# Second layer of a four-layer graph network on one core: 280 sorted columns instead of 224, loop bodies of 6 gathered groups and 16 tiles, six buffers of picked columns, transposes and in-degrees spread over 50 half steps

## The chip, the cores and the metric

The kernel runs on one core of one Trainium2 chip. The metric is the device time of one execution in microseconds (us). A profiled execution also has a span, from its first to its last instruction.

The engines are named as the profile names them: PE (TensorE, matrix multiply; PEld is its weight load), DVE (VectorE), ACT (ScalarE), POOL (GpSimd, which here mostly issues indirect DMAs) and SP (SyncE, which issues plain DMAs). Each runs its own queue in order; they meet only at semaphores. `wait_ge(s, n)` holds a queue until semaphore `s` has reached `n`; `.then_inc(s, 1)` raises it when the instruction has finished.

## The reference, cut to what matters

There are 3125 nodes with 48 features and 100000 edges (`src`, `dst`, type 0 to 7, weight), sorted by `dst`. Many more edges point to low node numbers than to high ones, since `dst` is 3125 times the square of a uniform number. Four layers each take `h = relu(layernorm(x))` and add their result to `x`. The change concerns the second:

```
h1  = relu(einsum('ni,rij->nrj', h, weight1) + bias1)    # 8 relations r
h2  = einsum('nrj,rjo->nro', h1, weight2)
msg = h2[src, rel_type] * norm                            # one row of 48 per edge
agg = segment_sum(msg, dst, num_segments=3125)
x   = x + relu(agg + bias2)
```

The first and third layers multiply by the adjacency matrix (dst by src, counts of edges, here 3200x3200 in fp16); the fourth runs an MLP over all edges.

## The kernel before, in words

**Columns.** The edges lie in SBUF as 784 columns of 128 edges, in the order of `dst`.

**Adjacency loop (lines 1447 to 1483 on DVE, 806 to 832 on PE, 1157 to 1178 on ACT).** 392 steps build the adjacency matrix. In each step DVE writes two wide one-hots (L1453), every second step a further one (L1456); PE multiplies them; ACT stores the result. Beside its first 8 x 28 steps (`HOOKED`), `between(at)` on each engine hangs the counting sort of the next paragraph at fixed step numbers.

**Counting sort.** The first `SC` = 224 columns (the low `dst`, where edges are dense) are sorted by bucket: 25 pieces of 125 source nodes, times the two halves of the 8 relations, so 50 buckets, two to a pair. POOL works out the bucket code `QH` and the record of each edge (lines 619 to 649). DVE writes an indicator for each bucket twice (`buckets`), PE counts with it (`totals`), then, from step 96, ranks with it (`rank`, three matmuls for each bucket); ACT copies the rank out of PSUM (L1155), and POOL multiplies it with the indicator and adds it up (L668, L669). When all 25 pairs are done POOL scatters the records, one indirect DMA (L679) for each of the 224 columns, into a table in HBM, in which each bucket begins at a new tile of 128 edges. Rows of it come back in `BACK` (L683), and DVE takes from them the node window of each tile (`sorted_rows`, L1578 to L1592), during the matrix products of layer 2, after their fifth chunk.

**Layer 2, the table.** PE, ACT and DVE work out `h2` for all nodes and relations and SP writes it to HBM, as `msg_table` (L497). Then DVE unpacks the sorted rows (L1612 to L1632), clears the accumulator (L1634) and raises `s_most1`, for which PE, SP and the first index copies wait.

**Layer 2, the loop (`body1`).** It handles the edges in two ways at once.

- A *group* is four unsorted columns. ACT copies their indices (L1210), POOL gathers them from `msg_table` with four indirect DMAs (L697) into `GM`, one of four slots. DVE writes weighted one-hots of the target node (`one_hot1`, L1654), 64 wide (`WU`), PE multiplies (`segments`, L940), and DVE adds the 48x64 result to the accumulator at the window of the group (`add1`, L1674).
- A *tile* is one sorted column. SP loads 125 table rows of its bucket (`TB`, L518) and, for four tiles at a time, the source numbers, broadcast over all partitions (`RROW`, L513). DVE makes a one-hot of the source from `RROW`, 512 wide for four tiles (L1645), and a mask of the relation (L1646, L1648); PE picks the rows (`tile_gather`, L955); ACT applies the mask, four narrow instructions for each tile (`pick`, L1218), into `TMP1`, two slots; DVE sums over the relations (L1662) and writes a one-hot of the target (L1663), 128 wide (`WT`); PE multiplies (`tile_segment`, L948) and DVE adds (`tile_add`, L1682).

There are 140 groups and 280 tiles: 35 bodies of four groups and eight tiles. In step k of a body DVE handles the one-hots of group k, the messages of step k-1, the group add of k-1 and the tile adds of k-2. The first 32 groups (`PEEL`) are written out, and beside the first 28 of them run the 52 chunks that transpose the adjacency matrix back for layer 3 (`transpose_pairs` on PE, L842 and L845; `lower_blocks` on ACT, L1184; `upper_blocks` on DVE, L1487; one pair of PSUM banks), about two to a group. The in-degrees (L852) follow in the last four of the 32. After them comes a short computation of coefficients on DVE, ACT and PE (L1737 to L1743, L994), then a rolled loop over the other 27 bodies, and `finish1`.

If a group or a tile covers more target nodes than its window, everything is run again with the windows shifted (`most1 // WT` extra passes). For the inputs used here the widest group covers 33 nodes more than its first (window 64 before, 48 after) and the widest tile 113 (window 128 before) and 142 (window 144 after), as worked out from the inputs of the reference: there is one pass in both kernels.

## Time and profile before

| what | value |
|---|---|
| median of 3 runs | 2859.29 us (2855.02 to 2860.81) |
| the profiled execution's own time | 2867.34 us |
| its span | 2865.6 us |
| mean granted TensorE clock | 0.880 |
| PE busy | 2278.8 us (80%) |
| DVE busy | 1852.4 us (65%) |
| POOL busy | 1637.7 us (57%) |
| ACT busy | 977.6 us (34%) |

A busy share is a mean over stages that have different limits. The stages in the span are: up to 66 us the preparation, to 375 the adjacency loop, to 541 its first transposes and layer 1, to 617 the table of layer 2, to 1362 the loop of layer 2, to 1810 layer 3, and from 1850 on the loop of layer 4. The granted clock is a share of the highest level, 2.4 GHz; 0.5 is 1.2 GHz.

### The profile page before, as it was taken

The page shows a single profiled execution, that of the slowest core. Times are in us where ns is not written, and L with a number is a line of the kernel's source. Part 1 is how long each engine was busy: PE and PEld are TensorE (multiplying, and loading weights), DVE is VectorE, ACT ScalarE, POOL GpSimd, SP SyncE. Part 2 cuts the span into 40 slices and gives each one's busy share as a digit, 9 for nine tenths or more (in the row PEclk, how much of TensorE's full clock was granted, in tenths as well). Part 3 has the DMA queues.
Part 4 walks back from the last instruction along what each step waited for, and adds up shares of the span by engine and source line. Part 5 has one row for each costly group of instructions (what it writes and reads, how often), then busy time and mean ns, then how long its engine had stood idle before and what let it go on. Part 6 is the DMA issues. An engine that isn't in the chain of part 4 may idle for free.

```text
span 2865.6 us, 68312 instructions
## 1 busy us (share of the span) xinstructions
PE 2278.8 (80%) x18737; PEld 1572.1 (55%) x18738; DVE 1852.4 (65%) x6335; ACT 977.6 (34%) x2660; POOL 1637.7 (57%) x1717
## 2 busy tenths in 40 slices
PE   2888899866676666666699999798888888888887
PEld 2433479655564444444699999544444444444443
DVE  7999975356756666666766666655555555555555
ACT  2655770125533333333000000244444444444442
POOL 6245777636667777776000000277777777777773
PEclk9999998859966665565799999699999999999997
DMA  1000000122223333332000000233333333333322
GB/s 38 1 1 10 1 3 3 44 60 62 67 61 73 70 70 73 70 70 60 13 2 3 2 2 2 36 53 53 51 52 52 52 52 51 52 52 52 51 53 31
DMA packets 249340, 115.06 MB, mean 40 GB/s; under 512 B 154019, under 2 KB 248059, under 8 KB 249184
## 3 DMA queue, kind: packets, MB, share of 16 engines
q1 hardware_dynamic: 198768, 79.14, 11.6%
q0 software_dynamic: 50416, 33.72, 8.6%
q8 instruction: 112, 1.84, 0.3%
q14 instruction: 44, 0.36, 0.0%
HBM read 104.79 MB, written 7.92 MB: 39 GB/s over the span
## 4 chain that ended last, share of the span: by engine, by line
POOL 24%; PE 21%; issue 19%; DMA 3%; DVE 2%; ACT 1%; POOLq 0%; DVEq 0%; ACTq 0%
POOL adj L723 17%; PE psum L875 12%; POOL scr L697 7%; DMA scr<-msg_table,scr 2%; PE psum L870 2%; PE psum L940 1%; DMA adj<-node_table,adj 1%; PE psum L955 1%; PE psum L1059 1%; PE psum L1069 1%; PE psum L1075 1%; PE psum L1053 1%; PE psum L1062 1%; PE psum L948 1%; PE psum L1037 1%
## 5 line engine op out<-in xcount | busy, mean ns | idle before, releaser
L723 POOL DMA_INDIRECT adj<-node_table,adj x784 | 753.1, 961 | 722.7 <-issue 702.0
L697 POOL DMA_INDIRECT scr<-msg_table,scr x560 | 537.6, 960 | 224.7 <-issue 157.4
L875 PE MATMUL psum<-scr,adj 128*128 128x144 bf16 x6600 | 414.5, 226 | 0.0
L875 PEld LDWEIGHTS psum<-scr,adj 128*128 128x128 f16 x6600 | 412.9, 98 | 0.0
L1218 ACT ACTIVATE scr<-psum,side 128x48 f32<-128x48 f32 x1120 | 233.4, 317 | 142.5 <-PE psum L955 103.4
L1883 DVE CAST adj<-psum 128x192 bf16<-128x192 f32 x196 | 70.1, 358 | 314.1 <-PE psum L1075 312.2
L940 PE MATMUL psum<-scr 128*48 128x64 f32 x1120 | 127.4, 282 | 165.3 <-DMA scr<-msg_table,scr 88.9
L1453 DVE TENSOR_SCALAR scr<-iota_all,scr 128x250 f16<-128x250 f16 (+1 forms) x784 | 240.6, 371 | 0.2 <-DVE scr L1423 0.2
L1166 ACT ACTIVATE adj<-psum 128x250 f32 (+1 forms) x392 | 181.5, 487 | 132.7 <-PE psum L820 128.4
L813 PE MATMUL psum<-scr 128*128 128x250 f16 (+1 forms) x784 | 188.3, 326 | 45.4 <-DVE scr L1456 20.9
L1053 PE MATMUL psum<-ident,adj 128*64 128x128 f32 x784 | 118.6, 274 | 131.2 <-issue 65.8
L1059 PE MATMUL psum<-adj 64*128 64x512 f32 x392 | 221.9, 646 | 0.8 <-ACT adj L1306 0.8
L1319 ACT ACTIVATE adj<-psum,adj 128x512 f32<-128x512 f32 x196 | 134.7, 687 | 255.0 <-PE psum L1069 248.6
L940 PEld LDWEIGHTS psum<-scr 128*48 128x48 f32 x1120 | 108.5, 172 | 200.0 <-issue 199.1
L1312 ACT ACTIVATE adj<-psum,adj 128x512 f32<-128x512 f32 x196 | 134.8, 688 | 227.2 <-PE psum L1062 227.2
L1069 PE MATMUL psum<-adj 128*128 128x512 f32 x392 | 211.7, 622 | 0.1
L955 PE MATMUL psum<-scr 125*128 125x192 f32 x560 | 195.2, 493 | 11.6 <-DVE scr L1645 7.6
L1075 PE MATMUL psum<-adj 128*128 128x48 f32 x1568 | 196.6, 269 | 0.8 <-ACT adj L1319 0.8
L1075 PEld LDWEIGHTS psum<-adj 128*128 128x128 f32 x1568 | 193.2, 194 | 2.8 <-ACT adj L1319 2.4
L1053 PEld LDWEIGHTS psum<-ident,adj 128*64 128x64 f32 x784 | 71.9, 111 | 220.8 <-issue 219.3
L679 POOL DMA_INDIRECT rec_table<-rel_b,idx_msg x140 | 140.3, 1002 | 45.9 <-issue 45.0
L1062 PE MATMUL psum<-adj 128*128 128x512 bf16 x588 | 162.2, 385 | 0.0
(363 smaller groups left out, 3817.3 us busy)
## 6 DMA issues: line engine op xcount, KB each, us to landing
scr<-msg_table SPq DMA_DIRECT2D x280, 93.8 KB
adj<-rel_rows SPq DMA_DIRECT2D x196, 128.0 KB
adj<-node_table,adj POOLq DMA_INDIRECT x784
scr<-msg_table,scr POOLq DMA_INDIRECT x560
scr<-src_rows SPq DMA_DIRECT2D x70, 128.0 KB
adj<-in_edge_attr_dram SPq DMA_DIRECT2D x390, 16.0 KB
msg_table<-scr SPq DMA_DIRECT2D x25, 192.0 KB, 1.9
rec_table<-rel_b,idx_msg POOLq DMA_INDIRECT x140
```

The costliest lines, as they stand in the source:

```text
L697: pool.indirect_dma_start(out=GM[:, k, t * D:(t + 1) * D], out_offset=None, in_=msg_table, in_offset=bass.IndirectOffsetOnAxis(ap=IDX[:, k ...
L723: pool.indirect_dma_start(out=G3[:, k, t, 0:D], out_offset=None, in_=node_table, in_offset=bass.IndirectOffsetOnAxis(ap=IDX3[:, k, t:t + 1 ...
L875: last = nc.tensor.matmul(psum[:, 3 + (b - 1) % 5, (m - m0) * PART:(m - m0 + 1) * PART], lhsT=adj_blk[:, q, m, :], rhs=parts[:, q, :, :], ...
L940: last = nc.tensor.matmul(psum[0:D, USEG[k % 2], 0:WU], lhsT=GM[:, k, t * D:(t + 1) * D], rhs=OH1[:, k % 2, t, :], start=(t == 0), stop=(t ...
L955: nc.tensor.matmul(psum[:, 6 + t % 2, 0:RG * D], lhsT=OHT1[0:QB, t * P:(t + 1) * P], rhs=TB[0:QB, t, :], start=True, stop=True).then_inc(s ...
L1053: last = nc.tensor.transpose(psum[0:64, 4, t * P:(t + 1) * P], G3[:, k, t, :], ident[:, :])
L1059: nc.tensor.matmul(psum[:, k % 2, :], lhsT=W1AC[0:64, :], rhs=GT[0:64, k % 2, :], start=True, stop=False)
L1062: last = nc.tensor.matmul(psum[:, k % 2, :], lhsT=PD[:, bass.ds(window * (3 * HID) + c * HID, HID)], rhs=OHT[:, k % 2, :], start=False, st ...
L1069: nc.tensor.matmul(psum[:, 2 + k % 2, :], lhsT=W2M, rhs=R1[:, k % 2, :], start=True, stop=True).then_inc(s_z2, 1)
L1075: last = nc.tensor.matmul(psum[:, 5, t * D:(t + 1) * D], lhsT=R2[:, k % 2, t * P:(t + 1) * P], rhs=W3M, start=True, stop=True)
L1218: last = nc.scalar.activation(TMP1[:, u, r * D:(r + 1) * D], psum[:, 6 + u, r * D:(r + 1) * D], ACT.Copy, scale=MG[:, s, t, r:r + 1])
L1453: last = vec.tensor_scalar(OHQ[:, (2 * k + t) % RING, 0:NT * WINS[k % 2]], iota_win[k % 2], code_c[:, cut(i * UNR + (k % 2 * NH + k // 2 * ...
```

## The change

- `SC` goes from 224 to 280 sorted columns. There are then 126 groups (504 gathers and not 560) and 336 tiles (and not 280), in 21 bodies of six groups and 16 tiles: `HALVES` gives 3, 3, 2, 3, 3, 2 tiles for the six steps of a body. There are 280 scatters.
- `WU` goes from 64 to 48, `WT` from 128 to 144.
- The slots of `GM` go from four to three; those of `TMP1` from two to six, those of the tile messages and their one-hots (`WG`, `OHD`) from four to six.
- The one-hot of the source is made for two tiles at a time, 256 wide, 8 a body. `RROW` keeps one buffer, reloaded every four tiles.
- `PEEL` goes from 32 to 54 steps: 50 of them carry the 52 chunks of transposes, about one each; in-degrees run as soon as their row is complete, up to two rows in every second step.
- The sort: its elementwise work goes from POOL to DVE (and two copies to ACT). The rank needs no mask: the diagonal of `TRI` holds 49152, so the right bucket's entry is the highest, and DVE takes a maximum over PSUM (`highest`, 128 x 560, 25 times). It starts earlier: buckets at step 4 instead of 20, ranks at 76 instead of 94 and every second step instead of every fifth, done at step 131; `HOOKED` goes from 8 to 5.
- Before the loop of layer 2, `s_most1` is raised ahead of the wait for the table and of the clearing of the accumulator, and PE's release for the first index copies (`s_seg`) no longer waits for `s_most1`. DVE's unpacking no longer waits for the table.

```diff
-SC = 224
-SH = SC // 2
+SC = 280
+NPART = 4
+SH = SC // NPART
 QB = N // NT
 RG = 4
 NBK = NT * (8 // RG)
 ST = SC + NBK + 6
 SG = ST // 4
 UG = (NC - SC) // 4
-BODY = UG // 4
+BODY = UG // 6
+HALVES = (3, 3, 2, 3, 3, 2)
+EARLIER = (0, 3, 6, 8, 11, 14)
 PADC = ST - SC
 NCX = NC + PADC
 PAIRB = -(-NBK // 2)
-WU, WT = 64, 128
-SROWS = [(0, 94), (94, 187), (187, ST)]
-HOOKED = 8
-RSTEP = 5
+WU, WT = 48, 144
...
+            def highest(j):
+
+                dve.wait_ge(s_rank, j + 1)
+                found = psum[:, 2 * (j % 2):2 * (j % 2) + 2, 0:SC]
+                if j == 0:
+                    dve.wait_ge(s_hilo, 2)
+                    vec.tensor_copy(RANK, found).then_inc(s_max, 1)
+                else:
+                    dve.wait_ge(s_max, j)
+                    vec.tensor_tensor(RANK, RANK, found, ALU.max).then_inc(s_max, 1)
+
...
+            def records():
+
+                dve.wait_ge(s_dstcol, 1)
+                V.do(vec.scalar_tensor_tensor(DCOL, SRCC, 1.0 - P * REL, DCOL, ALU.mult, ALU.add))
+                V.do(vec.scalar_tensor_tensor(DCOL, MSGC, float(P), DCOL, ALU.mult, ALU.add))
+                dve.wait_ge(s_save, 16)
+                dve.wait_ge(s_rec, 1)
+                for c0, c1, frec in FREC:
+                    vec.scalar_tensor_tensor(frec[:, :, 0], RANK[:, 0, c0:c1], -float(QB), DCOL[:, c0:c1], ALU.mult, ALU.add).then_inc(s_frec, 1)
+
...
+            dve.wait_ge(s_isave, 16)
+            dve.sem_inc(s_most1, 1)
+            dve.sem_inc(s_goht, 1)
+            for s in (s_acc, s_gacc, s_gw):
+                dve.sem_inc(s, 2)
+            dve.wait_ge(s_tab[0], 16 * ((NT + 1) // 2))
+            dve.wait_ge(s_tab[1], 16 * (NT // 2))
...
             pe.wait_ge(s_h2c, NT)
+            pe.sem_inc(s_seg, 3)
             pe.wait_ge(s_most1, 1)
-            pe.sem_inc(s_seg, 4)
             pe.sem_inc(s_gg, 4)
...
+            def tile_one_hots(p, n, pair):
 
                 dve.wait_ge(s_rb, n * 16 + 16)
-                dve.wait_ge(s_gg, n * 4 + 4)
-                vec.tensor_scalar(OHT1, RROW, iota_p[:, 0:1], None, ALU.is_equal).then_inc(s_goht, 1)
+                dve.wait_ge(s_gg, pair * 2 + 2)
+                vec.tensor_scalar(OHT1[:, p * 2 * P:(p + 1) * 2 * P], RROW[:, p * 2 * P:(p + 1) * 2 * P], iota_p[:, 0:1], None, ALU.is_equal).then_inc(s_goht, 1)
+
...
+            def tile_messages(k, c, e, begun):
+
                 if begun:
-                    dve.wait_ge(s_gseg, e - 3)
-                vec.tensor_reduce(WG[:, 2 * v + u, :], TMP1[:, u, :].rearrange("p (r f) -> p f r", f=D), AX.X, ALU.add)
-                vec.tensor_scalar(OHD[:, 2 * v + u, :], iota_256[:, 0:P], rel_b[:, cut(c, 1)], None, ALU.is_equal).then_inc(s_gw, 1)
+                    dve.wait_ge(s_gseg, e - HALVES[(k - 1) % 6])
+                for i in range(HALVES[k]):
+                    dve.wait_ge(s_gtmp, e + (i + 3))
+                    vec.tensor_reduce(WG[3 * (k % 2) + i], TMP1[3 * (k % 2) + i].rearrange("p (r f) -> p f r", f=D), AX.X, ALU.add)
+                    vec.tensor_scalar(OHD[3 * (k % 2) + i], iota_256[:, 0:WT], rel_b[:, cut(c + i, 1)], None, ALU.is_equal).then_inc(s_gw, 1)
...
+            def tile_adds(k, regs, g, e):
+
+                for i in range(HALVES[k]):
+                    dve.wait_ge(s_gacc, e + (i + 2))
+                    at = window_of(regs[i], WT)
+                    vec.tensor_tensor(at, at, psum[0:D, TSEG[k % 2], WT * i:WT * i + WT], ALU.add).then_inc(s_gacc, 1)
...
+                for k in range(6):
+                    if k % 3 == 0:
+                        dve.load(gbase, base_all[0:1, cut(i * 16 + k // 3 * 8, 8)])
                     if extra:
-                        extra(b * 4 + k, 0)
-                    if k % 2 == 0:
-                        tile_one_hot(k // 2, c + 2 * k, n + k // 2, None)
+                        extra(b * 6 + k, 0)
+                    for t in range(EARLIER[k] + EARLIER[k] % 2, EARLIER[k] + HALVES[k], 2):
+                        tile_one_hots(t // 2 % 2, n + t // 4, pair + t // 2)
+                        if t % 4 == 0:
+                            tile_masks(t // 4 % 2, c + t, n + t // 4)
                     one_hot1(k, d + (ST + 4 * k), g + k)
                     if not (first and k == 0):
-                        for u in range(2):
-                            tile_message((k + 1) % 2, u, c + (2 * k - 2 + u), e + (2 * k - 2 + u), not (first and k < 3 and isinstance(b, int)))
+                        before = EARLIER[k - 1] - (16 if k == 0 else 0)
+                        tile_messages((k - 1) % 6, c + before, e + before, begun or not first or k > 2)
                         if extra:
-                            extra(b * 4 + k, 1)
-                        add1((k - 1) % 4, ubase[k], g + (k - 1), e + (2 * k - 4) if not (first and k < 2) else e)
...
                     if not (first and k < 2):
-                        for u in range(2):
-                            tile_segment(k % 2, u, e + (2 * k - 4 + u))
+                        tile_segments((k - 2) % 6, e + (EARLIER[k - 2] - (16 if k < 2 else 0)), not (first and k < 4 and isinstance(b, int)))
                     if not (first and k == 0):
-                        segments((k - 1) % 4, g + (k - 1), used + (64 if k else 0))
+                        segments((k - 1) % 6, g + (k - 1), used + (64 * ((k - 1) // 3 + 1)), COUNTED[b * 6 + k] if extra else ())
                     if extra:
-                        extra(b * 4 + k, 1)
-                    for u in range(2):
-                        tile_gather(2 * (k % 2) + u, n + k // 2, e + (2 * k + u), tused + (k // 2 * 16 + 16))
+                        extra(b * 6 + k, 1)
+                    for t in range(EARLIER[k], EARLIER[k] + HALVES[k]):
+                        tile_gather(t % 4, pair + t // 2, e + t, tused + (t // 4 * 16 + 16))
...
+            def pick(slot, u, t, s, n, e, free):
 
                 act.wait_ge(s_gg, e + 5)
                 act.wait_ge(s_gmask, n + 1)
-                act.wait_ge(s_gw, e + 1)
+                if free is not None:
+                    act.wait_ge(s_gw, free + 3)
                 for r in range(RG):
```

## Rows read from the trace of the kernel before

**Rows 1.** Stretches of the layer 2 loop: start:end, us, busy PE, PEld, DVE, ACT, POOL, clock, DMA share, GB/s

```profile
617.00:825.00 208.00, 137.10 (x1756) 118.66 (x1754) 129.27 (x464) 95.67 (x341) 134.94 (x141) 0.82 0.27 61
825.00:1361.00 536.00, 353.94 (x1729) 256.69 (x1728) 349.06 (x1349) 197.68 (x968) 402.71 (x419) 0.63 0.31 70
```

**Rows 2.** POOL in time: start us, us, engine line op, idle before

```profile
839.20 1.20 POOL L697 DMA_INDIRECT scr<-msg_table,scr  x1 [0.30 <-issue]
```

**Rows 3.** Waits from 617 to 825 us: total, times, longest

```profile
PE psum L842 <- ACT adj L1184: 59.0, 48, 1.7
```

**Rows 4.** DVE in time, one body from 822.65 to 839.08 us

```profile
822.65 0.49 DVE L1645 TENSOR_SCALAR scr<-scr,iota_p 128x512 f32<-128x512 bf16 x1 [2.90 <-issue]
...
823.62 1.21 DVE L1654 TENSOR_SCALAR scr<-iota,rel_b,norm_c 128x64 f32<-128x64 f16 x4
824.51 0.47 DVE L1662 TENSOR_REDUCE idx_src<-scr 128x48 f32<-128x192 f32 x1
...
825.67 0.21 DVE L1674 TENSOR_TENSOR scr<-scr,psum 48x64 f32 x1
826.04 0.28 DVE L1682 TENSOR_TENSOR scr<-scr,psum 48x128 f32 x1 [0.16 <-DVE scr L1674]
826.57 0.28 DVE L1682 TENSOR_TENSOR scr<-scr,psum 48x128 f32 x1 [0.25 <-PE psum L948]
826.77 0.97 DVE L1654 TENSOR_SCALAR scr<-iota,rel_b,norm_c 128x64 f32<-128x64 f16 x4
...
839.08 0.49 DVE L1645 TENSOR_SCALAR scr<-scr,iota_p 128x512 f32<-128x512 bf16 x1 [1.62 <-issue]
```

**Rows 5.** DVE in time, adjacency loop: with a bucket pair, and without

```profile
102.11 0.42 DVE L1456 TENSOR_TENSOR scr<-scr 128x512 f16<-128x512 f16 x1
...
103.59 0.42 DVE L1456 TENSOR_TENSOR scr<-scr 128x512 f16<-128x512 f16 x1
...
301.17 0.41 DVE L1456 TENSOR_TENSOR scr<-scr 128x512 f16<-128x512 f16 x1
...
302.44 0.42 DVE L1456 TENSOR_TENSOR scr<-scr 128x512 f16<-128x512 f16 x1
```

**Rows 6.** DVE in time, four wide one-hots beside POOL's rank work

```profile
221.32 2.71 DVE L1453 TENSOR_SCALAR scr<-iota_all,scr 128x450 f16<-128x450 f16 x4
```

**Rows 7.** POOL in time, the rank work of the same moment

```profile
221.20 1.09 POOL L668 TENSOR_TENSOR x<-x 128x448 f32<-128x448 f32 x1 [2.38 <-ACT x L1155]
```

**Rows 8.** DVE in time, around the loop of layer 2

```profile
582.71 0.21 DVE L1578 TENSOR_SCALAR scr<-rel_b 94x128 f32<-94x128 f32 x1
...
611.55 0.73 DVE L1632 TENSOR_TENSOR rel_b<-rel_b,psum 128x560 f32<-128x560 f32 x1
...
620.52 0.49 DVE L1645 TENSOR_SCALAR scr<-scr,iota_p 128x512 f32<-128x512 bf16 x1 [2.06 <-DMA scr<-src_rows]
...
816.86 1.60 DVE L1738 TENSOR_TENSOR small<-small 1x1 f32<-1x1 f32 x9 [2.79 <-ACT small L1247]
...
1361.71 0.28 DVE L1682 TENSOR_TENSOR scr<-scr,psum 48x128 f32 x1 [0.25 <-DVE scr L1682]
```

**Rows 9.** POOL by line: count, ns min/median/max, first to last start us

```profile
L679 POOL DMA_INDIRECT rec_table<-rel_b,idx_msg x140: 967/972/1793, 266.3 to 450.6; - x140
L679 POOL DMA_INDIRECT rec_table<-scr,idx_msg x84: 967/971/1967, 451.9 to 560.5; - x84
...
L697 POOL DMA_INDIRECT scr<-msg_table,scr x560: 949/955/1195, 617.1 to 1354.3; - x187
```

**Rows 10.** DVE by line: count, busy us and mean ns, idle before

```profile
L1487 DVE COPY adj<-psum 128x1024 f16<-128x1024 f16 (+3 forms) x104 | 58.2, 572 | 50.4 <-PE psum L845 48.4 <-issue 0.8 <-PE psum L842 0.3
```

**Rows 11.** PE in time, one group and two tiles of the rolled loop

```profile
1150.42 1.06 PE L940 MATMUL psum<-scr 128*48 128x64 f32 x8 [1.76 <-issue]
1151.41 1.65 PE L955 MATMUL psum<-scr 125*128 125x192 f32 x4
1152.99 1.09 PE L948 MATMUL psum<-idx_src 128*48 128x128 f32 x4
```

436 lines of the change are left out of this document (214 added, 222 removed).

## The prediction

> **What bounds the kernel now.** I read the stretches first, then waits and engines in time inside the stretch that changes. The loop of layer 2 takes 1362 - 617 = 745 us. In its rolled part, 825 to 1361, POOL is busy 402.7 us on 419 gathers [rows 1], and each gather is followed by 0.30 us in which nothing is waited for [rows 2]: with the median of 0.955 us [rows 9] that is 1.255 us a gather, 5.02 us a group, 20.1 us a body of four. POOL sets the pace there, while DVE is busy for 349 of 536 us [rows 1]. But DVE has less to spare than that says. In the body from 822.65 to 839.08 DVE never waits for PE for more than 0.25 us, since the gathers had run ahead during the coefficients, and it takes 16.4 us on its own [rows 4]. In the 32 written-out groups before, the pace is 24.5 us a body (620.52 to 816.86, eight bodies [rows 8]) where POOL needs 20.1: PE waits 59 us there, 48 times, until ACT has emptied the one pair of transpose banks [rows 3].
>
> The adjacency loop is bound by DVE. Two steps take 1.27 us undisturbed and 1.48 with a bucket pair between them [rows 5]: 392 steps and 50 pairs are 249 + 10.5 = 259.5 us. It takes 309 (66 to 375). The other 49 us arise beside POOL's elementwise work: four wide one-hots, which with another instruction fit into 1.27 us elsewhere, last 2.71 us [rows 5, 6] while POOL multiplies ranks [rows 7]; that 25 times, and some at the start.
>
> The Trainium skill has a rule for this, in "SBUF — State Buffer", Who interferes with whom: a DVE instruction in a 2-port mode or with two SBUF inputs and a GpSimd one block each other for a whole instruction. By that rule all of the 49 us go with POOL's work, and rows 6 and 7 agree with it; by the rows alone I could only say that they coincide.
>
> **The adjacency loop and the sort.** DVE keeps 249 us of steps. A bucket pair costs 1.48 - 1.27 = 0.21 us at 224 columns [rows 5]; at 280 between 0.21 and 0.26; with 0.24, 50 make 12 us. `highest` is 25 times a two-operand pass over 560 elements of PSUM; the nearest row, 128x560, has 0.73 [rows 8], less some overlap: 17.5 us. Some 20 smaller operations (codes, records, counts, starts, places), at most half the size of that row, 0.35 each: 7. Waits for PE and ACT where the sort changes engine: 2, and 1 because POOL now makes `TRI` and `STEPW` beside DVE's preparation. Together 288.5 instead of 309: 20.5 us earlier, between 12 and 24.
>
> The scatters begin when step 131 is done: 66 + 84 + 12 + 17.5 + 10 = 189 us. They go at (560.5 - 266.3)/223 = 1.32 us each [rows 9]; 280 make 369, so the last issues at 558. Three DMAs bring the rows back; no row prices them, and I take 7 us, twice the 3.4 between the release of SP at the loop's start (617.1, with POOL's) and the use of its row DMA (620.52) [rows 8, 9]. So 565. `sorted_rows` stood at 582.7 [rows 8] and would stand at 562. This cover is used up: DVE waits 3 us there, between 0 and 7, and each 0.01 us in a scatter's price is 2.8 us. Everything from there on is 17.5 us earlier.
>
> **The start of the loop.** DVE's first tile one-hot, at 620.52, waited for the row DMA [rows 8], which SP could issue only after the accumulator was cleared. Now that DMA runs beside the clearing (below 3 us); 336 instead of 280 columns in the unpacking take 1 of them back. Start: 620.5 - 17.5 - 2 = 601. The gathers start some 27 us earlier, near 590, as they no longer wait for unpacking and clearing; that only puts POOL ahead.
>
> **A body of six groups and 16 tiles on DVE** [rows 4]. Group one-hots: 824.51 - 823.62 = 0.89 at 64 wide, for 48 between 0.67 and 0.89, taken 0.83. A message: (825.67 - 824.51)/2 = 0.58, with a 144-wide one-hot 0.59. Group add 0.40. Tile adds: 0.53 from one to the next, each waiting for the one before, 0.20 behind the last, with 144 columns 0.55 and 0.22. A step with three tiles: 0.83 + 1.77 + 0.40 + 1.10 + 0.22 = 4.32; with two: 3.18; four and two of them 23.6. Source one-hot and masks: 823.62 - 822.65 = 0.97 for four tiles; in two halves between 0.97 and 1.37, taken 1.0 near the first, as the elements are the same: 4.0. Register loads and the loop's branch: 1.62 before L1645; one load of eight more, between 1.6 and 3.2, taken 2.5. Sum 30.1 us. (The same sum for the old body gives 16.3; measured 16.4.)
>
> POOL: 24 gathers, 30.1 us. The body is thus bound by two engines at once, and the 56 saved gathers, worth 56 x 1.255 = 70 us on POOL, count only as far as DVE follows. I take 31.2 a body, 12 bodies: 374 us; bounds 30.1 and 33. Three slots for the gathers suffice: a slot is asked for again two groups, 10 us, after its issue ended, and DMAs of this size land within some 4 (3.4 for the row DMA).
>
> **The written-out part**, 9 bodies. DVE has 52 copies of 0.57 us more [rows 10]: 3.3 a body, 33.4. The wait for ACT's copy goes, for there is one chunk a step, so a full step lies between two uses of the banks; late next is DVE itself. Six slots of picked columns let ACT run ahead and cost nothing. In-degrees, spread, lie on PE beside it. Before, this part ran 4.4 us a body above the dearest engine; I leave 2.1 of it: 35.5, bounds 33.4 and 38. 9 x 35.5 = 319.5, less 3 for what the first body lacks.
>
> Coefficients: from the end of the part to 822.65, 5.8 us behind 816.86 and 2.8 idle before it [rows 4, 8]: 8.6, now fully on the path. `finish1`: 6.
>
> **Sum.** 601 + 316.5 + 8.6 + 374 + 6 = 1306, against 1362 for the last tile add [rows 8]: 56 us earlier. Nothing behind it changes. The profiled execution, 2867.3 us, becomes 2811; the median of the runs lies 8 lower: **2803 us**. All terms at their low ends give 2766, all at their high ends 2855.
>
> **Rivals.**
> - *POOL stays the bound.* If DVE's body is 28 us and not 30, the rolled bodies take POOL's 30.1 and the others 31.3: 107 us gained, 2752. For it: operations of DVE overlap, and half the terms are rounded up. Against: the old body came out right to 0.1 us.
> - *The single row buffer.* `RROW` is reloaded after the last of two half one-hots, and the next block's first is only one step away, twice a body behind a step of two tiles (some 4 us); before it was two steps. DVE's first use came over 3 us after the issue at the loop's start. If one reload a body is late by 1.5 us, 21 bodies lose 32: 2835.
> - *PE becomes the bound, and it is slower than before.* At the lower clock (0.5; the rolled part has 0.63, [rows 1]) a group costs PE 0.99, a pick 0.79, a tile product 0.49 [rows 11], 0.55 at 144 wide: 6 x 0.9 + 16 x 1.34 = 26.8, and 1.6 as the third pick of a step waits for ACT: 28.4. Transposes and in-degrees: 137.1 us busy at 0.82 [rows 1] are 225 at 0.5, less 32 x 3.7 for groups and tiles: 107, or 12 a body. If the clock stays low throughout, written-out bodies take 40.4 and rolled ones, with three engines near their limit, 34: 22 us lost, 2881. It decides from a clock under about 0.6 in the first part. Against: PE had 0.82 there at 66% busy, and is to be busier now.
> - *The gathers stretch.* Where one lasted 1.20 us [rows 2], its period was 1.50. If all did, 504 take 756 us from 590 on and end the loop at 1352: 2849. Against: DVE had no gap at all in the adjacency loop, and the scatters beside its last third still have a median of 0.972 [rows 9].
>
> "SBUF — State Buffer" of the Trainium skill states it as a trap (SBUF: two separate sides): while DVE is in a 2-port mode, GpSimd can't write the descriptors of its DMAs. DVE goes from 65% to near 95% busy beside the gathers; by that page the last rival would be the forecast, by rows 9 it is the least likely.
>
> An extra pass is excluded by the inputs: widest tile 142 of 144, widest group 33 of 48.
>
> **Chances.** Forecast, with DVE as the bound and its own range 2775 to 2845: 0.68. POOL the bound 0.08, row buffer 0.10, PE and slower 0.07, gathers stretch 0.03, anything else, half of it a loss, 0.04. The range 2768 to 2852 leaves out most of the first and of the PE case. A change of 0.2%, 6 us, is about what a measurement tells from none. Faster by more: 0.89; within: 0.03; slower: 0.08.
>
> **What would show it.** Adjacency loop: wide one-hots without stretches, its end near 354; `places` near 189; last scatter near 558, and a short wait of `sorted_rows`. Layer 2 loop: first gather near 590, DVE's first source one-hot near 601, a rolled body of 31 us with DVE hardly waiting for PE, POOL waiting now and then for index copies; written-out bodies of 35 us without PE's wait for ACT; the last add near 1306. Wrong, if DVE waits for row DMAs each body, if the clock is below 0.6 in the first part, if a gather's period exceeds 1.26, or if the scatters end so late that DVE stands before `sorted_rows` for more than 7 us.

## The result

The changed kernel takes 2761.5 us in the median of four runs (2756.1 to 2770.8), the kernel before 2857.2 (2854.4 to 2860.8): ratio 0.9668, 95% interval 0.9638 to 0.9697, 96 us faster. I had forecast 2803 us and a range from 2768, so it is 6.5 us below the range. The profiled execution went from 2867.3 us to 2756.1.

### The profile after

The two stretches of layer 2's loop, written-out part and rolled part, answer to [rows 1] (start:end, us, busy PE, PEld, DVE, ACT, POOL, clock, DMA share, GB/s).

```profile
597.00:903.00 306.00, 234.80 (x2241) 188.91 (x2241) 238.78 (x901) 163.39 (x682) 201.85 (x212) 0.80 0.36 80
903.00:1276.00 373.00, 261.26 (x1348) 182.50 (x1348) 292.72 (x1137) 174.41 (x837) 265.60 (x280) 0.72 0.37 84
```

VectorE in time around the loop, against [rows 8]: the end of `places`, the adjacency loop's last one-hots, `sorted_rows`, the first source one-hot, and the last tile add.

```profile
184.54 0.31 DVE L1450 TENSOR_SCALAR idx_msg<-scr 128x280 uint32<-128x280 f32 x1
...
352.76 0.58 DVE L1486 TENSOR_SCALAR scr<-iota_all,scr 128x450 f16<-128x450 f16 x2
...
559.78 0.22 DVE L1611 TENSOR_SCALAR scr<-rel_b 112x128 f32<-112x128 f32 x1
...
597.68 0.34 DVE L1678 TENSOR_SCALAR scr<-scr,iota_p 128x256 f32<-128x256 bf16 x1
...
1276.38 0.29 DVE L1720 TENSOR_TENSOR scr<-scr,psum 48x144 f32 x1 [0.15 <-DVE scr L1720]
```

GpSimd by line, against [rows 9]: scatters, layer 2's gathers, the last layer's gathers.

```profile
L633 POOL DMA_INDIRECT rec_table<-rel_b,idx_msg x168: 954/958/1784, 185.7 to 404.6; - x168
L633 POOL DMA_INDIRECT rec_table<-norm_c,idx_msg x112: 952/958/1779, 405.9 to 552.1; - x112
...
L651 POOL DMA_INDIRECT scr<-msg_table,scr x504: 938/944/1241, 581.2 to 1264.3; - x168
...
L677 POOL DMA_INDIRECT adj<-node_table,adj x784: 940/944/1752, 1729.4 to 2723.3; - x196
```

VectorE at the head of a rolled body and at the next head, 30.77 us on, against [rows 4]:

```profile
931.61 0.30 DVE L1720 TENSOR_TENSOR scr<-scr,psum 48x144 f32 x1 [0.15 <-DVE scr L1720]
934.59 0.35 DVE L1678 TENSOR_SCALAR scr<-scr,iota_p 128x256 f32<-128x256 bf16 x1 [2.68 <-issue]
...
962.41 0.29 DVE L1720 TENSOR_TENSOR scr<-scr,psum 48x144 f32 x1 [0.15 <-DVE scr L1720]
965.36 0.35 DVE L1678 TENSOR_SCALAR scr<-scr,iota_p 128x256 f32<-128x256 bf16 x1 [2.66 <-issue]
```

And who waits in the rolled part (903 to 1276 us: engine, tile, line, waited for, total, times, longest):

```profile
POOL scr L651 <- issue: 86.3, 265, 2.1
...
PE psum L923 <- DVE scr L1678: 63.8, 27, 3.9
...
DVE scr L1678 <- issue: 41.7, 24, 4.3
...
POOL scr L651 <- ACT scr L1174: 12.4, 15, 2.2
```

Of VectorE's idle time there, less than 5 us is a wait for another engine or a transfer; the rest is its head, 2.7 us of each body, and the chains of its own adds and masks. TensorE waits for VectorE's source one-hots. GpSimd is right behind: its gathers, with the 0.3 us after each, fill 352 of the 373 us. So VectorE is the bound. Up to the last tile add the gain is 1361.7 - 1276.4 = 85.3 us: 22.8 before the loop (first source one-hot 620.5 to 597.7), 62.5 in it (741.2 to 678.7). Behind it the same code took 1503.9 us before (span less last add) and 1477.5 after.

The end of the written-out part: its last tile add, and the first source one-hot of the rolled part, with the coefficients between them.

```profile
895.20 0.30 DVE L1720 TENSOR_TENSOR scr<-scr,psum 48x144 f32 x1 [0.15 <-DVE scr L1720]
...
902.99 0.35 DVE L1678 TENSOR_SCALAR scr<-scr,iota_p 128x256 f32<-128x256 bf16 x1 [4.32 <-issue]
```

### The profile page after: what moved, and what is told of

The parts are those of the page before. It is cut to its first block, busy times and chain, and to the rows that moved or that the text cites. A ratio compares the mean times of both kernels' runs of the same rounds, so it can differ in the third digit from the quotient of the medians.

```text
span 2753.9 us, 69116 instructions
## 1 busy us (share of the span) xinstructions
PE 2269.0 (82%) x18953; PEld 1563.8 (57%) x18954; DVE 1883.9 (68%) x6605; ACT 1014.4 (37%) x2847; POOL 1539.3 (56%) x1633
## 4 chain that ended last, share of the span: by engine, by line
POOL 20%; PE 16%; issue 14%; DVE 2%; POOLq 0%; ACT 0%; DMA 0%; DVEq 0%; ACTq 0%
POOL adj L677 20%; PE psum L830 12%; PE psum L825 2%; PE psum L1000 1%; PE psum L1022 0%; PE psum L1032 0%; PE psum L1038 0%; PE psum L1025 0%; POOLq L670 0%; PE psum L1016 0%; DMA adj<-node_table,adj 0%; PE psum L848 0%; DVE scr L1852 0%; ACT scr L1229 0%; DVE adj L1905 0%
## 5 line engine op out<-in xcount | busy, mean ns | idle before, releaser
L677 POOL DMA_INDIRECT adj<-node_table,adj x784 | 742.7, 947 | 716.3 <-issue 701.6
L651 POOL DMA_INDIRECT scr<-msg_table,scr x504 | 478.9, 950 | 219.0 <-issue 150.9
L923 PE MATMUL psum<-scr 125*128 125x192 f32 x672 | 225.7, 456 | 161.5 <-DVE scr L1678 94.3
L633 POOL DMA_INDIRECT rec_table<-rel_b,idx_msg x168 | 166.2, 989 | 181.7 <-DVE idx_msg L1450 128.1
L923 PEld LDWEIGHTS psum<-scr 125*128 125x128 f32 x672 | 139.3, 249 | 212.2 <-issue 205.4
L768 PE MATMUL psum<-scr 128*128 128x250 f16 (+1 forms) x784 | 183.6, 322 | 27.5 <-DVE scr L1489 12.9
L1486 DVE TENSOR_SCALAR scr<-iota_all,scr 128x250 f16<-128x250 f16 (+1 forms) x784 | 200.0, 319 | 0.6 <-DVE scr L1389 0.2
L1183 ACT ACTIVATE scr<-psum,side 128x48 f32<-128x48 f32 x672 | 141.0, 311 | 117.6 <-PE psum L923 113.4
L1917 DVE TENSOR_SCALAR adj<-iota,rel_b 128x128 bf16<-128x128 f16 x784 | 163.1, 283 | 0.0
```

The costliest lines, as they stand in the source:

```text
L633: pool.indirect_dma_start(out=rec_table, out_offset=bass.IndirectOffsetOnAxis(ap=idx_msg[:, PADC + c:PADC + c + 1], axis=0), in_=frec[:, c ...
L651: pool.indirect_dma_start(out=GM[:, k % 3, t * D:(t + 1) * D], out_offset=None, in_=msg_table, in_offset=bass.IndirectOffsetOnAxis(ap=IDX[ ...
L677: pool.indirect_dma_start(out=G3[:, k, t, 0:D], out_offset=None, in_=node_table, in_offset=bass.IndirectOffsetOnAxis(ap=IDX3[:, k, t:t + 1 ...
L768: last = nc.tensor.matmul(psum[:, 4 + k % 4, 0:NT * WINS[k % 2]], lhsT=OHR[:, k // (HB // 2) % 2, :, k % 2, j], rhs=OHQ[:, (2 * k + j) % R ...
L923: nc.tensor.matmul(psum[:, 6 + t % 2, 0:RG * D], lhsT=OHT1[0:QB, t * P:(t + 1) * P], rhs=TB[0:QB, t, :], start=True, stop=True).then_inc(s ...
L1486: last = vec.tensor_scalar(OHQ[:, (2 * k + t) % RING, 0:NT * WINS[k % 2]], iota_win[k % 2], code_c[:, cut(i * UNR + (k % 2 * NH + k // 2 * ...
```

## Experiments

Ratios are to the kernel before on the same chip. "Last add" is the start of layer 2's last tile add in the profile: it shows the loop without what comes behind. A difference in ratio of 0.0010 is 2.9 us, and by the intervals the difference of two ratios is uncertain by some 8 to 14 us. "The changed kernel" below is after_again, on the same chip as the first experiments, or the profile of the result (`after`).

```
kernel          ratio    95% interval        last add   span
after_again     0.9669   0.9642 to 0.9696    1277.4     2758.4
spread28        0.9740   0.9711 to 0.9769    1297.3     2781.4
tmp3            0.9740   0.9724 to 0.9756    1310.5     2790.6
upper_act       0.9681   0.9641 to 0.9721    1277.1     2765.4
gather3         0.9661   0.9635 to 0.9688    1275.9     2759.0
dve_more        0.9668   0.9637 to 0.9699    1284.5     2776.3
pool_busy       0.9721   0.9693 to 0.9748    1293.4     2782.0
double          0.9739   0.9708 to 0.9770    1300.0     2782.1
peel114         0.9608   0.9582 to 0.9633    1265.2     2749.7
late_loads      0.9567   0.9543 to 0.9592    1253.8     2738.5
late_peel114    0.9528   0.9504 to 0.9552    1236.8     2721.6
late_pad        0.9582   0.9564 to 0.9599    1235.9     2738.7
before_spread   0.9855   0.9836 to 0.9874    1334.7     2827.0
before_late     0.9995   0.9985 to 1.0004    1363.9     2860.6
before_pad      0.9972   0.9956 to 0.9988    1361.6     2850.2
before_again    (one run, no ratio)          1363.9     2860.8
```

### The spread of the transposes

```
-        BEFORE = [j * len(CH) // (PEEL - 4) for j in range(PEEL - 3)]
+        BEFORE = [min(len(CH), j * len(CH) // 28) for j in range(PEEL - 3)]
```

> The 52 transposed groups of blocks are spread over 28 halves, as the kernel before had it, instead of 50; the written-out part stays 54 groups long. Theory of the prediction (a transposed group costs VectorE its copy and a wait wherever it stands): within 3 us of the changed kernel. Rival (two groups in one step wait for the one pair of PSUM banks, one group per step doesn't, and this is why the written-out bodies took 33.0 us rather than the forecast 35.5): 12 to 25 us slower, in the first five written-out bodies, with VectorE waiting for the transposes there.

The rival holds: 20.7 us slower by the medians, 19.9 in the last add. The first five bodies take 43.6, 40.0, 44.2, 39.4 and 36.2 us, the next three, without a transpose, 29.1 in the mean: 58 us above that for 52 transposed groups, 1.1 us each. In the changed kernel the first eight take 269.2 us, 36 above 8 x 29.1: 0.7 us each. The waits of spread28, 598 to 805 us, show where:

```profile
DVE adj L1520 <- PE psum L800: 41.8, 34, 3.6
PE psum L797 <- ACT adj L1148: 36.2, 36, 1.5
```

With two groups in a step TensorE's second one waits for ScalarE's copy out of the one pair of banks, VectorE waits for that group, and everybody behind VectorE. In the kernel before, it was the same wait [rows 3].

The same edit there, `PEEL = 32` to `PEEL = 56`:

> The kernel before with 14 of its 35 bodies written out instead of 8, and its 52 transposed groups spread over 52 halves instead of 28. Theory (two transposed groups in one step wait for the one pair of PSUM banks; that is the price, in either kernel): 12 to 22 us faster than before. Rival (in the kernel before GpSimd's gathers set the pace, 16 x 1.26 = 20.2 us per body, and the written-out bodies only catch up): under 5 us faster.

The last add comes 27 us earlier, above the theory's range; the whole gains 41, but 12 of the 39 us between the spans arise behind layer 2, of which below. The first 13 bodies now take 20.1 us in the mean, which is GpSimd's own 16 x 1.255. In the kernel before, only the first five were slower, 24.9 us; the next two, still with transposes, took 20.0, and the eighth 32.0 up to the coefficients (784.86 to 816.86). That last excess is another one: the in-degrees stand there, four times in TensorE's queue, before:

```profile
798.76 4.19 PE L852 MATMUL psum<-onesh,adj 128*128 128x1 f16 x150
```

27 us is about a third of the 85 us that the change gains up to the last add. But GpSimd bounds the kernel before and VectorE the changed one, so the two need not add up.

### The buffers of picked columns

```
-  TMP1[3 * (k % 2) + i]          same = EARLIER[k - 2] - ...      pick(3 * (k % 2) + j, ...)
+  TMP1[i]                        same = EARLIER[k - 1] - ...      pick(j, ...)
```

> ScalarE picks into three buffers used in turn instead of six. It may fill one again only when VectorE has added up the column that was there, one half earlier instead of two. Theory (VectorE is the bound and ScalarE has 167 us of work in 356: a later pick is still in time in the rolled bodies, but in the written-out ones, where ScalarE also copies the lower blocks, it is not): 3 to 12 us slower, rolled bodies at 30.75 to 31.0 us. Rival 1 (ScalarE, TensorE's banks and VectorE go in lock step with three buffers): rolled bodies over 32 us, 20 us or more slower. Rival 2 (the three further buffers bring nothing anywhere): within 2 us.

Neither: 20 us slower by the ratio, 33 in the last add (the profiled execution of tmp3 lies 4 us above its median, that of after_again 2 below), 27 of it in the written-out bodies (34.6 to 38.3 us and the last 41.3); rolled ones stay at 30.6 to 31.7. In tmp3, 600 to 760 us:

```profile
PE psum L923 <- ACT scr L1183: 27.0, 17, 2.3
...
DVE adj L1520 <- PE psum L800: 25.4, 17, 3.6
ACT scr L1183 <- DVE idx_src L1700: 23.1, 12, 3.8
```

ScalarE waits for VectorE, TensorE for ScalarE, VectorE for TensorE. ScalarE has some 0.9 us of lower copy ahead of its picks in these steps, and without the buffers it can't start them early.

### Which engine

VectorE's 52 upper copies given to ScalarE (`nc.scalar.activation(..., ACT.Copy)` ahead of each lower copy):

> The 52 copies of transposed blocks into the upper half in layer 2 (31 us of VectorE in the profile, and 15 to 30 us of waits for the transposes) are made by ScalarE, which copies the lower half already. Theory (VectorE's copies are the whole excess of the nine written-out bodies, 33.0 us against 30.75): the bodies fall to GpSimd's 30.0 to 30.5 us, 20 to 27 us faster than the changed kernel. Rival 1 (TensorE's transposes at the low clock set these bodies): within 4 us. Rival 2 (ScalarE's longer copies hold up its picks and through them TensorE and VectorE): 5 to 20 us slower.

No gain (rival 1's number). Not for rival 1's reason: from 600 to 760 us TensorE waits 12.9 us for the lower copies, which now come after the upper ones from the same pair of banks, and 31.5 us for picks, where the changed kernel has 16.1. The work went from one link of a ring to another.

One gather in four left out (`for t in range(3)`):

> Each group gathers three of its four columns; the fourth is multiplied as its buffer happens to hold it, so the output is not the reference's. GpSimd's work falls from 24 x 1.25 = 30.0 us per body to 22.5 us. Theory (VectorE's own queue sets the rolled bodies at 30.7 us, and the lock step of TensorE, ScalarE and VectorE the written-out ones): rolled bodies stay at 30.3 to 30.8 us, the last tile add comes 0 to 6 us earlier. Rival (GpSimd's gathers are the limit, or their transfers hold up the others): rolled bodies under 29 us, over 20 us faster than the changed kernel.

As the theory has it: rolled bodies 30.6 to 31.0 us, the last add 0.5 to 1.6 us earlier. GpSimd just waits more, for the index copies that TensorE's groups release (903 to 1276 us):

```profile
L651 POOL DMA_INDIRECT scr<-msg_table,scr x210 | 199.1, 948 | 164.9 <-ACT scr L1174 111.5 <-issue 53.5
```

One copy more per group on VectorE (`vec.tensor_copy(spare, iota_256[:, 0:P])`):

> VectorE makes one more copy of 128 x 128 f16 per group of layer 2, into a tile that nobody reads. Theory (VectorE sets the pace everywhere in the loop): 126 copies of 0.15 to 0.25 us are paid in full, 17 to 30 us slower than the changed kernel, a rolled body 0.9 to 1.5 us longer. Rival 1 (GpSimd or TensorE sets it): under 5 us slower. Between the two if only the rolled bodies pay: 72 copies, 10 to 18 us.

Inconclusive as a time: no difference in the ratio, whose interval is 9 us each way. The profile has the last add 7 to 8 us later, 1.4 to 1.9 of it from before the loop, and a rolled body at 31.1 instead of 30.8 to 31.0, not the 0.9 us more that I had expected. The copy lasts 185 ns, but the next instruction starts 0.10 us after it, and at the head it runs in time that was idle. I had priced it by its duration and not by its distance to the next.

The kernel before with its loads moved (the edit is that of the next section):

> The kernel before with VectorE's loads of window bases behind the first half's one-hots, as in late_loads. Theory (its rolled bodies take 20.2 us, GpSimd's 16 x 1.26 us, and VectorE waits 77 us for TensorE in them, so GpSimd is the bound there and the loads at the body's head are hidden): the rolled bodies stay at 20.2 us, and the whole within 4 us of before, but for the written-out bodies, which may gain 1 us each. Rival (VectorE's head is paid in each of the 35 bodies there too): 20 to 40 us faster.

No change, as expected. The idle time at the heads goes, but more than half of it comes back ahead of the first message, and most of the rest as waiting for TensorE. The two kernels, 840 to 1340 us, before and then before_late:

```profile
L1645 DVE TENSOR_SCALAR scr<-scr,iota_p 128x512 f32<-128x512 bf16 x50 | 25.5, 510 | 42.9 <-issue 39.2 <-PE psum L955 3.7
L1674 DVE TENSOR_TENSOR scr<-scr,psum 48x64 f32 x101 | 21.4, 212 | 77.5 <-PE psum L940 77.1
```

```profile
L1662 DVE TENSOR_REDUCE idx_src<-scr 128x48 f32<-128x192 f32 x201 | 93.7, 466 | 21.1 <-issue 21.1
L1645 DVE TENSOR_SCALAR scr<-scr,iota_p 128x512 f32<-128x512 bf16 x51 | 25.9, 508 | 12.6 <-PE psum L955 10.0 <-issue 2.4
L1674 DVE TENSOR_TENSOR scr<-scr,psum 48x64 f32 x100 | 21.1, 211 | 83.9 <-PE psum L940 83.7
```

(L1662 had no idle time before it in the kernel before.) The test is a weak one, since it frees only some 16 of 500 us on VectorE. That GpSimd bounds these bodies rests more on their length: 16.4 us each in the first three whole ones behind the coefficients, where the gathers had run ahead, and 20.3 in the mean from the fifth on, within 0.2 us of GpSimd's 16 x 1.255. So GpSimd bound the rolled bodies before, and VectorE binds them now.

### The head of a body

```
-                dve.load(ubase, ...)            ahead of the body's first half
-                    if k % 3 == 0:
-                        dve.load(gbase, ...)    ahead of the half's one-hots
+                    one_hot1(k, ...)
+                    if k == 0:
+                        dve.load(ubase, ...)
+                    if k % 3 == 0:
+                        dve.load(gbase, ...)
```

> VectorE's two loads of window bases into registers stand behind the four one-hots of a body's first half instead of ahead of the body (and the third, of the fourth half, behind that half's one-hots). Nothing else changes. Theory (VectorE is the bound; its sequencer has just waited for the last tile add at the body's head, so that the loads are idle time there, 1.9 to 2.7 us per body, and behind 1.6 us of queued one-hots they are not): rolled bodies at GpSimd's floor of 30.05 us instead of 30.75, written-out ones 1 to 1.9 us shorter, 12 x 0.7 + 9 x 1.5 = 15 to 25 us faster than the changed kernel. Rival 1 (a load waits until VectorE is idle, wherever it stands): no change, within 3 us, or slower. Rival 2 (the head's idle time is the loop's branch and its address arithmetic): under 5 us in the rolled bodies, all of the gain in the written-out ones.

Faster by 0.0102 of the time of before, 29 us, above the theory's range; the last add 23.6 us earlier, inside it. Rolled bodies take 30.4 us, close to GpSimd's floor (24 x 1.25 = 30.0), the first eight written-out ones 31.6 instead of 33.7. But the loads' time is not hidden, as the theory had it. A head in late_loads, and the first message of that body:

```profile
947.47 0.52 DVE L1678 TENSOR_SCALAR scr<-scr,iota_p 128x256 f32<-128x256 bf16 x1 [0.35 <-issue]
...
951.53 0.47 DVE L1699 TENSOR_REDUCE idx_src<-iota_all 128x48 f32<-128x192 f32 x1 [1.90 <-ACT scr L1183]
```

The name of ScalarE in the last line misleads: the two picks that these messages need had ended at 944.70 and 945.47. What stands in the gap are the two loads, from 949.20 to 951.33. They last as long as in the changed kernel (`after` first, then late_loads):

```profile
L1731 DVEq TENSOR_LOAD <-base_all x21: 1412/1420/1430, 595.0 to 1241.6; - x21
L1734 DVEq TENSOR_LOAD <-base_all x42: 593/598/612, 596.4 to 1257.4; - x42
```

```profile
L1740 DVEq TENSOR_LOAD <-base_all x21: 1414/1419/1443, 599.9 to 1221.4; - x21
L1742 DVEq TENSOR_LOAD <-base_all x42: 591/598/618, 601.4 to 1237.0; - x42
```

VectorE's sequencer reaches the loads at 949.20, when the one-hots still run until 949.64, so they cover only 0.44 us of 2.1. A rolled body's idle time around them is 0.35 + 1.90 = 2.25 us instead of 2.66, which is 0.4 of the 0.6 us that a body gains. The larger part of the gain, 16.6 us, is in the first eight written-out bodies. There VectorE's idle time at the loads falls from 17.5 to 7.7 us (1.82 to 1.10 for the pair of them), and its wait for the transposes from 16.2 to 10.9. The move also changes who waits: the source one-hot now comes ahead of the loads, and TensorE's picks wait for it 25.9 us in the rolled part (886 to 1250 us) instead of 63.8. No run separates what the shorter idle time brings from what the earlier one-hot does.

Half the loop turns (two bodies per turn, on VectorE alone):

```
-            with dve.Fori(PEEL // 6, BODY) as i:
-                body1(i, i)
+            with dve.Fori(0, (BODY - PEEL // 6) // 2) as h:
+                i = dve.snap(h * 2 + PEEL // 6)
+                body1(i, i)
+                i = dve.snap(h * 2 + (PEEL // 6 + 1))
+                body1(i, i)
```

> VectorE's loop over the rolled bodies of layer 2 runs 6 turns of two bodies instead of 12 turns of one; the other engines are as they were. Theory (VectorE alone sets the pace of the rolled bodies, 30.75 us each, of which 2.7 us is the turn of its loop with its register loads; GpSimd is right behind with 24 x 1.25 = 30.0 us): six turns' idle time goes, about 1.2 us per body, of which GpSimd lets through 0.6 to 0.8: 6 to 10 us faster than the changed kernel. Rival (VectorE's idle time is slack that another engine would fill): within 2 us of it.

Wrong in sign: 19 us slower. The two heads of `double` in a row, in the middle of a turn (first row) and at the start of one (second):

```profile
936.68 0.38 DVE L1678 TENSOR_SCALAR scr<-scr,iota_p 128x256 f32<-128x256 bf16 x1 [2.29 <-issue]
...
971.92 0.35 DVE L1678 TENSOR_SCALAR scr<-scr,iota_p 128x256 f32<-128x256 bf16 x1 [6.93 <-issue]
```

The loop's turn is only 0.4 of the 2.7 us; the rest goes with the loads. And a turn over twice the code costs 4.6 us instead of 0.4. The trace says where: from the end of the loop's branch to the next instruction of VectorE's sequencer pass 4.4 to 5.1 us at each of the five turns of `double`, and 0.22 to 0.24 us at each turn of the changed kernel and of the one before. That it is the supply of instructions is argued, not shown.

More written-out bodies (`PEEL = 54` to `PEEL = 114`), then with the late loads:

> 19 of the 21 bodies of layer 2 are written out on TensorE, ScalarE and VectorE instead of 9, and the 52 transposed groups spread over 110 halves instead of 50. Theory (a rolled body pays 2.7 us at its loop's turn, most of which a written-out body doesn't; a transposed group costs 0.7 us in a step of its own, 1.1 us in a crowded one, and less where the steps beside it have none; GpSimd's 30.0 us is the floor): ten bodies at 30.0 to 30.3 instead of 30.75 and nine at 31 to 32 instead of 33.6, in all 15 to 27 us faster than the changed kernel. Rival 1 (spreading further gives nothing): 5 to 8 us faster. Rival 2 (the long straight code is not supplied fast enough, as the doubled loop body whose turn took 7.0 us instead of 2.7): slower, with idle time on VectorE that waits for nothing.

> The late loads and the 19 written-out bodies together. Theory (both gains add up until GpSimd's floor): 19 bodies at 30.1 to 30.6 us instead of the 31.6 us of the longer written-out part alone, in all 15 to 28 us faster than with the longer part alone and 30 to 45 us faster than the changed kernel. Rival (a step with a transposed group is bound by TensorE and ScalarE in turn, and not by VectorE): bodies stay over 31 us, under 10 us faster than the longer part alone.

peel114 gains 17 us, at the low end: 31.7 us in the first nine bodies as expected, but 31.4 instead of 30.0 to 30.3 in the next nine, which now carry transposes. late_peel114 gains 40 us over the changed kernel and 23 over peel114; its bodies take 30.2 us in the mean up to the coefficients. With a median of 2722.8 us it is the fastest version here, 4.7% below the kernel before.

### Contention with GpSimd

```
+            L.do(nc.gpsimd.memset(spare, 0.0))
+            for n in range(150):
+                L.do(nc.gpsimd.tensor_tensor(spare, spare, spare, ALU.add))
```

> GpSimd adds a tile of 128 x 90 f32 to itself 150 times while the adjacency loop runs and GpSimd would only wait for the places: what the sort on GpSimd did beside VectorE, without the sort. Theory (GpSimd's elementwise work lengthens VectorE's one-hots beside it, 371 ns against 319 in the two profiles, some 49 us for 86 us of such work, 0.57 us for each): 150 operations of 0.2 to 0.4 us are 30 to 60 us of work, and the end of the adjacency loop and the whole come 15 to 35 us later, with the one-hot's mean at 335 ns or more. Rival (the one-hots are shorter for another reason, such as where the tiles lie): within 3 us of the changed kernel, the mean stays at 319 ns.

The 150 operations of 0.39 us are 58 us of work, between 57.8 and 129.9 us. The places are done at 200.2 instead of 184.9, and the first scatter starts behind them at 201.0 instead of 185.7, so that GpSimd's own queue is not what is late. The first source one-hot comes 14.8 us later, the whole is 15 us slower (ratios 0.9721 and 0.9669). That is at the low end, and the mean of the wide one-hots is 329 ns, below the 335 expected: 0.26 us for each us of such work, and not 0.57. That GpSimd's arithmetic delays VectorE is shown. At this price the 86 us of such work before would explain 22 of the 49 us; operations of 448 columns may weigh more than those of 90, which was not tried, so the other half of the 49 us is not accounted for by a run.

### Behind layer 2

> The changed kernel once more, without an edit, to see what one chip and one execution do to it. Theory (the 26 us that the part behind layer 2 lost between the two profiles are mostly the spread of single executions): 2755 to 2768 us, and in its profile the part behind the last tile add of layer 2 lies between 1477 and 1503 us, not at 1477 again. Rival (the change shortened that part itself): again 1475 to 1480 us.

> The kernel before without an edit, for a second profile. Theory (a kernel's parts repeat from run to run within 3 us, as those of the changed kernel do): 461 us from the last tile add of layer 2 to the first gather of the last layer, and 1007 us of gathers, as in the first. Rival (one disturbed execution): 450 to 456 us and 994 to 1003 us.

Parts repeat: behind the last add 1481.0 us in after_again (1477.5 in the first profile) and 1497.0 in before_again (1503.9). The theory of after_again falls: the two executions of a kernel differ by 4 and 7 us, and 16 remain between the kernels even from the nearer two. So I moved the code, 40 idle increments on four engines, in the kernel before and in the fastest version:

> The kernel before with 40 semaphore increments that nobody waits for, on each of TensorE, VectorE, ScalarE and GpSimd, once, between layer 2 and the work behind it (by the 0.03 to 0.1 us of such instructions 1 to 4 us in all); all code behind them lies elsewhere. In the profiles of this case GpSimd's gather of the last layer takes 961 ns in the mean in the kernel before and 947 to 957 ns in kernels with the changed layer 2, whose last layer is the same code, and the part behind layer 2 1503 us against 1477 to 1492. Theory (where the code lies sets this, by chance): the mean moves by some ns and the part behind layer 2 comes out anywhere in 1480 to 1510 us plus the increments' time, the whole 0 to 20 us faster or 5 slower. Rival (the changed layer 2 leaves something behind that shortens the later parts): 961 ns and 1503 to 1508 us as before, the whole 1 to 4 us slower.

> The version with late loads and 19 written-out bodies, and 40 idle semaphore increments on each of four engines between layer 2 and what follows. In its profile the part from the last tile add to the first gather of the last layer took 463 us, in other kernels with the same code there 451.6 to 456. Theory (where the code lies sets this, not what it computes): it moves again, to 452 to 458 us plus 1 to 4 us for the increments, the whole 3 to 8 us faster. Rival (the longer written-out part costs these 10 us otherwise, through TensorE's clock for one): 463 to 467 us, the whole 1 to 4 us slower.

One correction: late_peel114 had 454.5 us from last add to first gather; the 463 in the expectation was misread. With the increments it has 472.0, and the whole is 15 us slower (0.9582 against 0.9528); behind the last add 1502.8 against 1484.8. In before_pad it is 456.8 instead of 461.4 to 466.7 (before, before_late, before_again), 1488.6 behind the last add instead of 1497.0 to 1503.9, and the whole is 8 us faster. The increments themselves cost 4 us (VectorE's gap before `cnt_in` 7.4 instead of 3.3 us). The propagation's first matmuls in late_peel114 and late_pad, 1230 to 1840 us:

```profile
L825 PE MATMUL psum<-scr,adj 128*128 128x144 bf16 x750 | 54.6, 237 | 29.2 <-DVEq L1836 17.3 <-DVEq L1864 9.9 <-issue 2.1
```

```profile
L827 PE MATMUL psum<-scr,adj 128*128 128x144 bf16 x750 | 60.3, 251 | 37.0 <-DVEq L1844 17.0 <-DVEq L1872 10.5 <-issue 9.5
```

The same instructions lose 7.4 us more to gaps in which nothing is waited for and 5.7 us in their own durations. Both lie in one place. The propagation is a loop of five turns with two passes each over the adjacency matrix. The first pass of a turn in late_peel114, and the same in late_pad:

```profile
1344.99 6.49 PE L825 MATMUL psum<-scr,adj 128*128 128x144 bf16 x75 [2.86 <-DVEq L1864]
```

```profile
1347.32 0.73 PE L827 MATMUL psum<-scr,adj 128*128 128x144 bf16 x9 [2.80 <-DVEq L1872]
1350.65 6.73 PE L827 MATMUL psum<-scr,adj 128*128 128x144 bf16 x66 [2.60 <-issue]
```

TensorE stops once more, for 2.1 to 2.6 us, soon after it has begun the second to fifth turn, and the granted clock is at its lower level (1.2 GHz) for 6.8 us there. In late_peel114 it stops for 1.0 us in two of the four turns and not in the others, and the lower level lasts 3.4 us or doesn't come. The four passes together take 175.4 us instead of 162.0, so these 13.4 us and the 4 us of the increments are the whole difference of 17.5 us. The same four passes take 174.2 us in before_again and 174.3 in before_late, 168.7 in before, 162.6 in before_spread and 159.5 in before_pad, and 161.4 and 159.7 in the two profiles of the changed kernel. So 14.5 of the repeatable 16 us lie in them. They are not the work of the changed layer 2: an edit that computes nothing takes them away in the kernel before and brings them on in the fastest version. But the kernel before had less of them in one execution than in the next, so the place of the code is not the whole account either, and which limit it meets is not shown.

## Why the prediction missed

The direction, the order of the stages and the bound of the rolled part were right; the time was 41.5 us too high. On the profiled executions it was 2811 against 2756.1:

- **Adjacency loop and sort: right.** `places` was done at 184.9 us (189 forecast), the loop at 353.3 (354), the last scatter at 552.1 (558): a scatter costs 1.313 us, not 1.32, and the places came 4 us early. `sorted_rows` stood at 559.8 (565), the first source one-hot at 597.7 (601): 3.3 us. The 49 us go as forecast, with a mean of 319 ns for the wide one-hots instead of 371; by pool_busy's price only 22 of them are shown to be GpSimd's doing.
- **Written-out part: the step that failed.** Forecast 316.5 + 8.6 = 325.1 us with the coefficients, measured 305.3 (597.7 to 903.0). The coefficients came out as forecast: 7.5 us from the end of the last tile add to the next source one-hot, with 8.6 forecast. The other 18.7 us are nine bodies that took 33.1 us in the mean and not 35.2. The term that was mis-sized is the one I worked out from no row: of the 4.4 us by which a written-out body had exceeded its dearest engine before, I left 2.1, though I had written that the wait behind it goes. It should have been near nothing. Of those 35 us in eight bodies, 24 lay in the first five, and before_spread shows them to be the wait for the one pair of banks: with one group per step its bodies take 20.1 us, GpSimd's own. The other 12 lay in the eighth body, beside the in-degrees that stood in its four steps, and the change spreads those too. At one group per step the changed kernel's first eight bodies take 33.7 us, 0.3 above the 33.4 that I had for VectorE alone. "Six slots of picked columns cost nothing" was true but too little: without them these bodies take 37 us.
- **Rolled part: right.** 31.2 us a body forecast, 31.0 measured; with `finish1` 373.4 us instead of 380, most of it because `finish1` adds 1.4 us and not 6. VectorE is the bound: gather3 shows that GpSimd is not, and late_loads that the time at VectorE's head counts. Its head, 2.5 forecast, has 2.7.
- **"Nothing behind it changes": wrong by 26.4 us in the profiles**, 16 of it repeatable, and nearly all of that in four turns of the propagation's loop. The code there is the same; idle instructions ahead of it move it as much.
- **The median against the profile:** the execution profiled before lay 8 us above its median, the one after 5 below.

3.3 + 19.8 + 6.6 + 26.4 = 56.1 us is the whole miss of the profile (54.9), but for rounding and the 0.5 us by which the time outside the span differs. Of the rivals, "POOL stays the bound" named the time best (2752) and is still refuted: GpSimd can do a body in 30.0 us and waits. The row buffer cost 1.2 us in the whole rolled part and not 1.5 a body. TensorE's clock was 0.80 and 0.72, above the 0.6 from which that rival decides. The gathers did not stretch: with VectorE busy 78% beside them (and not near 95%) their median is 944 ns, period 1.25 us. The trap of which the Trainium skill warns in "SBUF — State Buffer" (SBUF: two separate sides), that VectorE in a 2-port mode keeps GpSimd from writing its DMAs' descriptors, thus does not show in the gathers here; no trace tells whether VectorE was in such a mode beside them. The Trainium skill's rule on the same page (Who interferes with whom) agrees with pool_busy in direction: 58 us of GpSimd's additions cost VectorE 15 us.

The range failed for two reasons: both large errors had the same sign, and while the written-out part came out at its low bound (33.7 against 33.4), I gave the part behind layer 2 no bound at all.

## What to carry to other kernels

Where two things go through one pair of banks in turn, price the step by the wait, and spread them until each step has one: here it was worth 20 us in the changed kernel and 27 in the one before, while moving the copies to another engine of the same ring was worth nothing. Put loads into registers behind a batch of queued instructions, those first that other engines wait for. That hides only part of the loads, but they no longer stand in everybody's way; and it pays only on the engine that is the bound (29 us here, none in the kernel before). Where a trace names the engine that ended a wait, check when that engine was done. After a rewrite, compare the parts that were not touched as well: these moved by 16 to 26 us, and a forecast for a kernel of this length should allow for it.

## What was not expected of the hardware

- Two bodies per turn of VectorE's loop raised the idle time at the turn from 2.7 to 7.0 us, with 4.4 to 5.1 us between the branch and the next instruction instead of 0.2.
- Loads of 6 and of 8 registers take 1.42 and 0.60 us of VectorE's queue, and four queued one-hots ahead of them cover only part of it: VectorE was still idle for 1.9 us there in a rolled body and 1.1 in a written-out one.
- Forty idle increments per engine changed the time behind them by -8 us in one kernel and +18 us in another, most of it at the turns of one loop.
- GpSimd's indirect DMAs have their own level in each kernel: for all 784 of the last layer a median of 955 ns in one profile of the kernel before and 952 in the other, and 944 in both of the changed one, with the same code.
